# Respacing the jobs of one PSUM bank, scores every three units, and a ring of eight scan states

### What is the reference?

```python
x = x + attn_block(layernorm(x))        # x: (8, 512, 128)
x = x + ffn(layernorm(x))               # int4-rounded kernel + bias + low-rank part
# attn_block(x):
xn = layernorm(x) * ln_g + ln_b
dt_in, Bs, Cs = split(xn @ w_xproj)                     # 64, 64, 64
delta = softplus(dt_in @ w_dt + b_dt)
h[t] = exp(delta[t] * A) * h[t-1] + (delta[t] * xn[t]) * B[t]   # 128 channels x 64 states
y[t] = sum over n of h[t] * C[t]
ssm_out = (y + x * D_ssm) @ w_ssm_out
attn_out = windowed_attention(x) @ wo   # 16 heads, 4 of keys, blocks of 32 queries x 96 keys
conv_out = silu(causal_conv4(x) + b_conv)
mem_out = x @ w_wm + b_wm + 0.3 * softmax(x @ dec.T / sqrt(128)) @ dec
return x + 0.2 * attn_out + 0.45 * ssm_out + 0.15 * conv_out + 0.2 * mem_out
```

### Which lines change?

The units of many jobs move. The values' projection `v` goes from unit 62 to unit 21, behind `dtpre`; the softplus steps, the parts of u, the convolution (two taps a unit), its tanh and gate, the memory tiles, `q` and `k`, and the addition for the output get new units. Block k's scores go from unit 33k/10 (rounded down) to 6 + 3k. The first softplus correction, (sum - 1) - e, was one VectorE operation; now ScalarE does the subtraction of 1 and GpSimd (VectorE for the first batch) the subtraction of e. The gate writes in place instead of into `cs`, and the bias row is broadcast by the matmul's operand. The states' ring has eight places instead of four.

```diff
-PRE = {n: i for i, n in enumerate(["xaT", "xnT", "dtpre", "B", "C", "q", "k", "v"])}
+PRE = {n: i for i, n in enumerate(["xaT", "xnT", "dtpre", "v", "B", "C", "q", "k"])}
-JOB_AT = {13: ("t", "back"), 15: ("p", "xaT"), 17: ("p", "xnT"), 19: ("p", "dtpre"),
-          22: ("t", "zT"), 26: ("t", "ffn"), 28: ("m", "es0"), 32: ("p", "B"), 33: ("p", "C"), 34: ("m", "pt0"),
-          39: ("m", "conv"), 42: ("m", "es1"), 46: ("m", "es2"), 50: ("m", "pt1"), 51: ("m", "es3"),
-          55: ("m", "pt2"), 57: ("m", "pt3"), 58: ("p", "q"), 60: ("p", "k"), 62: ("p", "v")}
+JOB_AT = {13: ("t", "back"), 15: ("p", "xaT"), 17: ("p", "xnT"), 19: ("p", "dtpre"), 21: ("p", "v"),
+          23: ("t", "zT"), 26: ("t", "ffn"), 30: ("m", "es0"), 34: ("p", "B"), 35: ("p", "C"), 37: ("m", "pt0"),
+          40: ("m", "conv"), 43: ("m", "es1"), 47: ("m", "es2"), 51: ("m", "pt1"), 53: ("m", "es3"),
+          57: ("m", "pt2"), 59: ("m", "pt3"), 60: ("p", "q"), 62: ("p", "k")}
-N_EARLY = 6
+LAST_PROJECT = {60: (0, 1), 61: (2, 3), 62: (4, 5), 63: (6, 7)}
-    "normalise2": 20, "ffn": 25, "output": 27,
+    "normalise2": 20, "ffn": 25, "output": 29,
-    "softplus_logs": 21, "rounding": 23, "log1p": 24, "dt": 25, "u": 27, "high": 30, "r": 32,
-    "mid": 35, "lo": 37,
-    "tanh": 39, "gate": 40,
+    "softplus_logs": 21, "lost": 22, "log1p": 23, "dt": 24, "u": 25, "high": 28, "r": 30,
+    "mid": 33, "lo": 35,
+    "tanh": 40, "gate": 42,
-ROWS_AT = {"store": 14, "rows": 15}
-VALUE_DMA_AT = {0: (0, 1, 2), 1: (3, 4, 5), 2: (6, 7, 8), 3: (9, 10, 11)}
-PART_DMA_AT = {17: 0, 19: 1, 20: 2}
+ROWS_AT = {"store": 15, "rows": 14}
+VALUE_DMA_AT = {4: (0, 1, 2, 3, 4, 5), 5: (6, 7, 8), 6: (9, 10, 11)}
+PART_DMA_AT = {16: 0, 18: 1, 20: 2}
-SCORES_AT = {33 * k // 10: k for k in range(NBLK)}
+SCORES_AT = {6 + 3 * k: k for k in range(NBLK)}
...
-        hst = sb("hst", [128, 4, L])
+        hst = sb("hst", [128, 8, L])
...
+                if first(B):
+                    sp.wait_ge(const_ready, 3)
+                else:
+                    wait(sp, s_ready, B * NBLK + 1)
...
+                wait(act, sp_step, B * N_SP + SP["sum"])
+                nc.scalar.activation(sp_t[:, :], sp_t[:, :], ACT.Copy, bias=-1.0).then_inc(sp_step, 1)
...
-                    tap = s - JOB_SLOT["conv"] + TAPS - 1
-                    if 0 <= tap < TAPS:
-                        conv_tap(B, p, tap)
+                    for tap in range(TAPS):
+                        if s == JOB_SLOT["conv"] - 1 + tap // 2:
+                            conv_tap(B, p, tap)
...
-                v.scalar_tensor_tensor(sp_t[:, :], sp_t[:, :], 1.0, sp_e[:, :], ALU.subtract, ALU.subtract) \
-                    .then_inc(sp_step, 1)
...
-                for name in ("log1p", "dt", "u"):
+                for name in ("lost", "log1p", "dt", "u"):
...
-                wait(dve, prod_done, B * PAIRS + s // 2 - 1)
-                v.tensor_tensor_scan(hst[:, s % 4, :], kept, into[:, :], 0.0, ALU.mult,
+                wait(dve, prod_done, B * PAIRS + s // 2 - 3)
+                v.tensor_tensor_scan(hst[:, s % 8, :], kept, into[:, :], 0.0, ALU.mult,
...
-                g.tensor_tensor(prod[:, 2 * (m % 4):2 * (m % 4) + 2, :], hst[:, 2 * (m % 2):2 * (m % 2) + 2, :],
+                g.tensor_tensor(prod[:, 2 * (m % 4):2 * (m % 4) + 2, :], hst[:, 2 * (m % 4):2 * (m % 4) + 2, :],
```

More of the change, by code:

```diff
@@ L103 @@
 SP = {n: i + 1 for i, n in enumerate(
-    ["abs", "relu", "exp", "sum", "ln", "lost", "log1p", "dt", "u", "hi", "r", "mid", "lo"])}
+    ["abs", "relu", "exp", "sum", "less", "ln", "lost", "log1p", "dt", "u", "hi", "r", "mid", "lo"])}
 N_SP = len(SP)
@@ L176, in hybrid_block_kernel @@
         fb = sb("fb", [RANK, D])
-        bias_row = sb("bias_row", [1, NT, D])
+        bias_row = sb("bias_row", [1, D])
         x_sb = sb("x_sb", [128, NB, NT, D])
@@ L232, in hybrid_block_kernel @@
         cv_a = sb("cv_a", [D, L])
-        cs = sb("cs", [D, L])
         fT = sb("fT", [D, L])
@@ L326, in softplus_step @@
         def softplus_step(eng, B, name):
-            steps = {"log1p": (sp_l, sp_l, sp_t, ALU.subtract),
+            steps = {"lost": (sp_t, sp_t, sp_e, ALU.subtract),
+                     "log1p": (sp_l, sp_l, sp_t, ALU.subtract),
                      "dt": (dtv, sp_l, sp_r, ALU.add),
@@ L432, in load_weights @@
                                  (wf[:, :], ffn_w), (fa[:, :], ffn_a), (fb[:, :], ffn_b),
-                                 (bias_row[:, :, :], ffn_bias.rearrange("(a b n) -> a b n", a=1, b=1).to_broadcast([1, NT, D])),
+                                 (bias_row[:, :], ffn_bias.rearrange("(a n) -> a n", a=1)),
                                  (w_ssm[:, :], w_ssm_out), (w_x[:, :], w_wm)):
@@ L611, in softplus_exp @@
                 nc.scalar.activation(sp_t[:, :], sp_e[:, :], ACT.Identity, bias=1.0).then_inc(sp_step, 1)
+                wait(act, sp_step, B * N_SP + SP["sum"])
+                nc.scalar.activation(sp_t[:, :], sp_t[:, :], ACT.Copy, bias=-1.0).then_inc(sp_step, 1)
             def softplus_logs(B):
-                wait(act, sp_step, B * N_SP + SP["sum"])
+                wait(act, sp_step, B * N_SP + SP["less"])
                 nc.scalar.activation(sp_l[:, :], sp_e[:, :], ACT.Ln, bias=1.0).then_inc(sp_step, 1)
@@ L987, in project @@
                     mm(jobP[:, :], cs_id[:, :], cv_v[:, :], start=False, stop=False)
-                    ins = mm(jobP[:, :], cs_id[:, :], cs[:, :], start=False, stop=False)
+                    ins = mm(jobP[:, :], cs_id[:, :], cv_a[:, :], start=False, stop=False)
                 elif n < 6:
@@ L1008, in ffn_begin @@
                 fill("t", B, "ffn")
-                mm(jobP[:, :], ones_row[:, :], bias_row[:, :, :].rearrange("a t d -> a (t d)"), start=True, stop=False,
+                mm(jobP[:, :], ones_row[:, :], bias_row[:, :].unsqueeze(1).to_broadcast([1, NT, D]), start=True, stop=False,
                    skip_group_check=True)
@@ L1026, in body @@
             def body(B, p):
-                before[0] = ("p", B, "v")
+                before[0] = ("p", B, "k")
                 for s in range(UNITS):
@@ L1062, in body @@
                         mem_job(name, B, p)
-                    if last(B) and 0 < s - JOB_SLOT["pt3"] <= N_EARLY:
-                        project(B, p, s - JOB_SLOT["pt3"] - 1)
+                    if last(B):
+                        for n in LAST_PROJECT.get(s, ()):
+                            project(B, p, n)
             def tail(B, p):
-                for n in range(N_EARLY, N_PROJ - 1):
+                for n in range(8, N_PROJ - 1):
                     project(B, p, n)
@@ L1163, in ln_aggr @@
                 ins.then_inc(ln_step, 1)
-            def softplus_rounding(B):
-                dve.wait_ge(sp_step, B * N_SP + SP["ln"])
-                v.scalar_tensor_tensor(sp_t[:, :], sp_t[:, :], 1.0, sp_e[:, :], ALU.subtract, ALU.subtract) \
-                    .then_inc(sp_step, 1)
             def front(B, p):
@@ L1176, in front @@
                 first_tables()
-                softplus_rounding(B)
-                for name in ("log1p", "dt", "u"):
+                for name in ("lost", "log1p", "dt", "u"):
                     softplus_step(v, B, name)
@@ L1235, in conv_gate @@
                 wait(dve, ready["t"], B * N_TAIL - N_TAIL + 1)
-                v.scalar_tensor_tensor(cs[:, :], jobP[:, :], bconv_col, cv_a[:, :], ALU.add, ALU.mult).then_inc(cv_step, 1)
+                v.scalar_tensor_tensor(cv_a[:, :], jobP[:, :], bconv_col, cv_a[:, :], ALU.add, ALU.mult).then_inc(cv_step, 1)
                 wait(dve, cv_step, B * N_CV + CV["cs"])
@@ L1309, in body @@
                             ln_aggr(B + 1)
-                        if s == AT["rounding"]:
-                            softplus_rounding(B + 1)
                 unit_scan(B, UNITS - 1)
```

### What does the profiler show before the change?

The page is one execution under the profiler, slowest core; times in us unless marked ns, Lnnn a source line. Parts: engine busy times, 40 slices in busy tenths (PEclk is TensorE's granted clock), DMA queues, the critical chain, the costliest instruction groups (busy, mean ns, idle before and its releaser), DMA issues. The chain is left out here.

```text
span 1165.1 us, 19124 instructions
## 1 busy us (share of the span) xinstructions
PE 866.0 (74%) x4151; PEld 361.1 (31%) x4151; DVE 988.3 (85%) x2306; ACT 835.1 (72%) x2247; POOL 951.5 (82%) x668
## 2 busy tenths in 40 slices
PE   4477769687786787777786777867768687778775
PEld 2132323232333233333232333323233233333332
DVE  2699998888897997979989799788998989898992
ACT  4668786877778776777777777587776876766671
POOL 6479997988888887888979898698887988788892
PEclk8558998778897977979889788787989788897797
DMA  5845766565756566566656476555666566656640
GB/s 121 202 127 147 199 164 171 133 169 163 181 153 159 156 158 165 146 155 167 165 166 165 118 192 169 141 147 148 173 167 177 137 166 169 174 157 173 159 113 9
DMA packets 124397, 181.18 MB, mean 156 GB/s; under 512 B 29266, under 2 KB 41062, under 8 KB 124262
## 3 DMA queue, kind: packets, MB, share of 16 engines
q1 hardware_dynamic: 123974, 179.56, 58.9%
q10 hardware_dynamic: 288, 0.20, 0.1%
HBM read 170.79 MB, written 5.05 MB: 151 GB/s over the span
## 5 line engine op out<-in xcount | busy, mean ns | idle before, releaser
L1391 POOL TENSOR_TENSOR prod<-hst,C 128x1024 f32<-128x1024 f32 x256 | 601.7, 2353 | 156.7 <-DVE hst L1201 155.9
L1201 DVE TENSOR_TENSOR_SCAN hst<-decay,bank 128x512 f32<-128x512 f32 x384 | 459.5, 1206 | 16.0 <-POOL prod L1391 15.1
L659 ACT ACTIVATE decay<-wide,A_rep 128x512 f32<-128x512 f32 x384 | 273.9, 715 | 72.8 <-DVE hst L1201 55.0
L1189 DVE TENSOR_TENSOR bank<-bank,B 128x512 f32<-128x512 f32 x384 | 261.7, 681 | 48.8 <-PE bank L938 23.0
L905 PE MATMUL bank<-spread,sel_bc 96*128 96x512 bf16 x384 | 170.0, 444 | 145.3 <-DVE hst L1201 137.0
L673 ACT ACTIVATE prob<-s_sb,nmax 128x96 f32<-128x96 f32 x512 | 184.8, 363 | 1.5 <-DVE nmax L1214 0.5
L1407 POOL TENSOR_TENSOR uwide<-uwide,B 128x512 f32<-128x512 f32 x128 | 162.7, 1271 | 21.8 <-DMA uwide<-u_rows 21.8
L929 PE MATMUL bank<-prod,sel_red 128*32 128x512 f32 x1024 | 171.7, 750 | 2.0 <-POOL prod L1391 2.0
L1201 DVE TENSOR_TENSOR_SCAN hst<-bank,uwide 128x512 f32<-128x512 f32 x128 | 155.0, 1211 | 6.1 <-ACT bank L659 4.6
L938 PE MATMUL bank<-k,q 128*128 128x384 f32 x256 | 133.6, 609 | 7.3 <-DVE nmax L1214 4.8
L945 PE MATMUL bank<-ident,prob 128*96 128x128 f32 x512 | 99.4, 328 | 48.9 <-ACT ao L689 44.2
(11 more groups left out here) (188 smaller groups left out, 1014.6 us busy)
## 6 DMA issues: line engine op xcount, KB each, us to landing
wide<-dt_rows SPq DMA_DIRECT2D x512, 256.0 KB, 4.6
uwide<-u_rows SPq DMA_DIRECT2D x128, 256.0 KB, 4.1
spread<-parts SPq DMA_DIRECT2D x66, 32.0 KB, 3.4
x_sb<-in_L_attn_x_dram SPq DMA_DIRECT2D x8, 256.0 KB, 4.1
dt_rows<-sp_t SPq DMA_DIRECT2D x8, 256.0 KB, 3.9
out_dram<-outb SPq DMA_DIRECT2D x8, 256.0 KB, 2.3
vw<-v_tok SPq DMA_DIRECT2D x80, 16.0 KB, 3.3
u_rows<-uv SPq DMA_DIRECT2D x8, 64.0 KB, 3.6
```

The lines of the kernel that those rows point to most:

```text
L659: nc.scalar.activation(to, wide[m % SLOTS][:, s % 2, :], ACT.Exp, scale=A_rep[:, g:g + 1]).then_inc(exp_done, 1)
L1189: v.tensor_tensor(uP[s % 4][:, :], uP[s % 4][:, :], B2[p][:, :], ALU.mult).then_inc(dbx_done, 1)
L1201: v.tensor_tensor_scan(hst[:, s % 4, :], kept, into[:, :], 0.0, ALU.mult, ALU.add).then_inc(scan_done, 1)
L1391: g.tensor_tensor(prod[:, 2 * (m % 4):2 * (m % 4) + 2, :], hst[:, 2 * (m % 2):2 * (m % 2) + 2, :], C2[p][:, :].unsqueeze(1).to_broadcast([ ...
```

### How fast was the old version?

| | before |
|---|---|
| time, median of 3 (lowest to highest) | 1168.51 us (1164.86 to 1168.54) |
| profiled execution: its own time, span | 1166.9 us, 1165.1 us |
| VectorE busy | 988.3 us, 85% |
| GpSimd busy | 951.5 us, 82% |
| TensorE matmul busy | 866.0 us, 74% |
| ScalarE busy | 835.1 us, 72% |
| granted TensorE clock, mean | 0.83 |

### What happened to the run time?

Change in run time: -4.4%.

| | before | after |
|---|---|---|
| time, median of 4 (lowest to highest) | 1168.53 us (1164.86 to 1169.88) | 1115.86 us (1110.85 to 1122.44) |
| ratio, 95% interval | | 0.9557 (0.9501 to 0.9613) |
| profiled execution: time, span | 1166.9, 1165.1 us | 1114.23, 1112.4 us |
| VectorE busy | 988.3 us | 979.3 us |
| GpSimd busy | 951.5 us | 955.6 us |

The account below looks back on a forecast made before the run. VectorE was taken to set the pace. Waits summing to 120 us of its 177 us idle were counted, two fifths expected back: 1168.5 - 0.6 x 120 = 1097 us, range 1068 to 1135.

Parts of the forecast that it names:

- VectorE sets the pace, GpSimd has slack: Between 480 and 880 us: VectorE waits little for GpSimd, 6.1 us; GpSimd's waits show 19 us of slack per batch.
- The gate's wait for tanh: VectorE's idle time at the gate over the whole run: the change takes away 15.3 us.
- VectorE's wait for the four-state ring: VectorE's waits for the ring of four states, whole run: the change takes away 15.1 us.
- Scores ahead of the product with B: Product with B stood behind scores: 23.0 us go, counted whole, because block 0 now runs six units after the keys.
- The output's addition: Wait for the output's matmuls, 37.9 us, goes, since the addition comes three units behind their begin instead of two.
- The logarithm's wait: VectorE's wait for the logarithm, whole run: the change takes away 22.2 us.
- the subtraction behind it: VectorE's idle time at the subtraction behind the logarithm: 2.5 us in three batches, about 6 us in seven, goes.
- Two fifths of the counted waits come back: Of the 120 us taken from VectorE's idle time, two fifths return as other waits, mostly for TensorE's in-order queue.
- The strongest way to no gain: Blocks three units apart: transposes always wait for the shared bank's copy, 90 us; gains halved, about 1198 us; slower 0.06.

### Why the prediction held in direction and range, and which steps missed

**The cause of the gain.** VectorE paces the kernel, and the 52.7 us are 43.7 us less idle and 9.0 us less busy time of VectorE. The idle time went where jobs no longer wait for each other: 14.1 us in units 0 to 8, 9.4 in 9 to 19, 13.4 in 34 to 44, 7.0 in 45 to 63; only 2.5 us in units 20 to 33. Three parts were isolated. Starting the attention blocks six units later and spacing them by three, alone, took 16.9 us off the kernel before (idle time in units 0 to 8 went from 28.1 to 14.6 us). The ring of eight alone took 10.8 us off. Both together took 21.8 us off, not 27.7. Putting the gate back to one unit behind tanh cost the new kernel 11.3 us, little more than the scatter of its runs, but the wait itself came back whole (15.2 us). Added up, some 33 us of the 52.7 are traced to single moves. For the rest only the place is known: with ring and scores alone units 45 to 63 idled 19.7 us, with all moves 4.7. That the respaced memory, query and key jobs and the values' job moved away did this is only argued, since no run moved them alone. Nor was the clock separated from them: TensorE's mean granted clock was 0.83 with ring and scores alone and 0.87 with all moves, and its reducing matmuls took 750 ns before and 722 after. How much of the gain shorter matmuls gave, and why the clock rose, stays open.

**VectorE sets the pace, GpSimd has slack:** right. GpSimd's waits for scans fell from 155.9 to 94.4 us and did not vanish; a product still takes 2354 ns. The change had been expected to make GpSimd nearly as tight as VectorE; it is (busy 86 and 88% of the span).

**The gate's wait for tanh, 15.3 us, and VectorE's wait for the four-state ring, 15.1 us:** right as waits, too high as time. Both vanished. With the gate put back 15.2 us of wait returned and 11.3 us of time. The ring alone was worth 10.8 us, since 3.5 us came back at the gate; taken out of the new kernel, 13.4 us of wait returned and 7.3 us of time.

**Scores ahead of the product with B, 23.0 us, counted whole:** right at the start of the batch, where 19.6 of the 23.0 us lay and 0.5 are left; but VectorE waits 11.4 us there for the spreading of u, where it was 4.2. In units 20 to 33 the wait behind scores grew from 2.9 to 9.6 us, and over the whole run 14.3 us of it are left.

**The output's addition, 37.9 us, "since the addition comes three units behind their begin instead of two":** this step failed, and it was the largest term. The distance itself was misread: the matmuls begin at unit 25 in both kernels and the addition moves from 27 to 29, so it is four units behind. 9.6 us are the tail's and stayed. The other 28.3 us vanished from that line, but the lag was not their main cause. In units 20 to 22 ScalarE has the normalisation, the softplus and a logarithm between two table loads of 1.28 us, and then the copy of an attention block's values out of their bank, for which TensorE's next transposes wait; the output's matmuls stood behind those in TensorE's list. This is called the crowd here. With the logarithm left out of the kernel before and the lag untouched, the wait fell from 37.9 to 14.7 us and the time by 32.8 us. With only the attention blocks respaced, and the lag untouched, it fell to 22.0 us. With the lag put back in the new kernel, only 3.7 us of that wait returned (the median time rose by 9.8 us; the run that was profiled, one of the two shortest of six, was 4.5 us longer).

**The logarithm's wait, 22.2 us, and the subtraction behind it, 6 us:** this failed too. 8.4 us are the first batch's and stayed (9.0 after). In the other batches the wait moved to the reciprocal of the probabilities, 1.3 to 25.3 us: VectorE ran on to the next thing that ScalarE's crowd holds up. On the way it met a wait that is new there, 15.3 us for the spreading of u: TensorE has it behind transposes, which wait for ScalarE's copy, and behind the values' projection, which the change put at unit 21. VectorE's idle time in units 20 to 33 was 50.5 us and is 48.0 us. With the logarithm left out of the new kernel it is 23.4 us (15.9 of it the wait for the spreading), and the time 25.4 us less. Moving the correction off VectorE saved 6.0 us of its work and yet did not pay: with it back there the new kernel took 1106.12 us (1102.63 to 1107.94) instead of 1115.86 (1110.85 to 1122.44).

**Two fifths of the counted waits come back, mostly for TensorE's in-order list:** too little, and half of it elsewhere. Of the 120 us of waits counted, 53 us became time, so 56% came back or was never there to take; the terms were sound as records of where VectorE stood still, and wrong as a list of causes. What grew was VectorE's wait for ScalarE's probabilities (1.3 to 25.3 us) as much as that for TensorE's spreading (15.3 to 34.8 us). The sum was 19 us too low. That it still fell inside the range is in part luck: the share taken off for waits that come back was meant for something else, and it covered most of the two terms that failed.

**The strongest way to no gain, with blocks three units apart the transposes wait for the copy out of the shared bank every time:** it did not come. Over the whole run TensorE's transposes waited 47 times for 44.2 us before and 38 times for 58.3 us after: fewer and longer, the long ones in the crowd (3.4 to 3.9 us in units 20 to 22, where VectorE's new wait for the spreading of u stands behind them). The spacing of three units by itself made the kernel faster.

The Trainium skill, "ScalarE: Activation LUTs", section "What ACT_TABLE_LOAD costs", puts a load at about 1283 ns, and the trace agrees (1283 ns each, two a batch). The page adds a drain of about 1380 ns to every switch; in this trace the operation before a load ends 0.02 us ahead of it and the next begins 0.01 to 0.02 us behind it, and the measurement decides: no such gap is in the time here.

### What carries over to other kernels?

A wait names the instruction that stood still, not its cause: before counting several waits as a sum, follow each releaser back through its own engine's list, and count waits that lead to the same crowded engine once. In this kernel waits outside the crowd came off in good part (at the gate 11.3 us of time for 15.2 of wait, at the ring 7.3 to 10.8 for 13.4 to 15.1); the waits that the crowd made moved to the next consumer when their own line was rescheduled, and went when the crowd got less work. Work on the pacing engine can be worth keeping there, where that engine would stand idle anyway: 0.8 us a batch on VectorE cost less than 0.63 us more on ScalarE in its crowd and 1.26 us on GpSimd (which of these two counted more was not tried; the chain through ScalarE alone got 0.66 us a batch shorter).

### What did the runs show of the hardware?

A logarithm among exponentials cost ScalarE two table loads of 1283 ns a batch, 2.6 us with 0.63 us of work between them, and that was enough to cost the whole kernel 3.2 us a batch after the change (25.4 / 8) and 4.1 us before it (32.8 / 8). With VectorE and GpSimd both busy for a larger share (88 and 86%, from 85 and 82%) neither was seen to slow the other: the scan went from 1206 to 1209 ns and the product from 2353 to 2354 ns. TensorE's mean granted clock was 0.83 to 0.84 in every run of the kernel before and 0.86 to 0.87 in every run of the kernel after, though its matmuls are the same 4151; its busy share was 74 and 75%.
